# GpSimd adds the keys' two rotary products, and the keys' cosine product moves ahead of the score maximum

### What is the reference?

```python
def layer(x, l):                                   # six layers, x is 2048 x 128
    x = attn_layer(shift_tokens(x), Wqkv[l], q_scale[l], k_scale[l], Wo[l]) + x
    x = ffn_layer(shift_tokens(x), ln_g[l], ln_b[l], W1[l], b1[l], W2[l], b2[l]) + x
...
def attn_layer(x, Wqkv, qs, ksc, Wo):              # 16 heads of 64, windows of 32 tokens
    qkv = x @ Wqkv
    q, k, v = jnp.split(qkv, 3, -1)
    ...
    q = l2norm(q) * qs
    k = l2norm(k) * ksc
    freqs, scale = rotary_tables(n)
    cos, sin = (jnp.cos(freqs), jnp.sin(freqs))
    q = q * cos * scale + rotate_half(q) * sin * scale
    inv = 1.0 / scale
    k = k * cos * inv + rotate_half(k) * sin * inv
    out = local_attention(q, k, v)
    ...
    return out @ Wo
```

### What was edited?

GpSimd gets a new instruction per tile, the sum of the keys' cosine and sine products, behind its two sine products and thus ahead of the power of the next tile. VectorE keeps the queries' sum alone. Its cosine product of the keys moves from behind the queries' sum to a place behind the clamp and ahead of the score maximum and subtraction. All sizes and all results stay the same.

```diff
--- before.py
+++ after.py
@@ -1157,6 +1157,11 @@
                         g.wait_ge(added[p], done(n - 1))
                         sine_product(g, p, s)
 
+                    def add_keys(n):
+                        g.wait_ge(cos_done[1], done(n))
+                        g.wait_ge(sin_done[1], done(n))
+                        g.tensor_tensor(prod_c[1][:], prod_c[1][:], prod_s[1][:], ALU.add).then_inc(added[1], 1)
+
                     def ffn_power(f):
                         g.wait_ge(f_eps, done(f))
                         g.tensor_tensor(frstd[:], frstd[:], minus_half[:, 0:4], ALU.pow).then_inc(f_rstd, 1)
@@ -1176,6 +1181,7 @@
                                 make_table(n, l, tile_at(c, k, 0), parity(k, 0))
                                 sines(n, 1, parity(k, 0))
                                 sines(n, 0, parity(k, 0))
+                                add_keys(n)
                             for m in outputs_at(l, c, k):
                                 power3(g, m)
 
@@ -1219,10 +1225,10 @@
                                         tab[s][:, 2 * p, :].unsqueeze(1).broadcast_to([P, HEADS, DIM_HEAD]),
                                         ALU.mult).then_inc(cos_done[p], 1)
 
-                    def add_products(n, p):
-                        v.wait_ge(cos_done[p], done(n))
-                        v.wait_ge(sin_done[p], done(n))
-                        v.tensor_tensor(prod_c[p][:], prod_c[p][:], prod_s[p][:], ALU.add).then_inc(added[p], 1)
+                    def add_queries(n):
+                        v.wait_ge(cos_done[0], done(n))
+                        v.wait_ge(sin_done[0], done(n))
+                        v.tensor_tensor(prod_c[0][:], prod_c[0][:], prod_s[0][:], ALU.add).then_inc(added[0], 1)
 
                     def soft_in(n):
                         v.wait_ge(sc_full, done(n))
@@ -1316,6 +1322,8 @@
                                 sums(n, 0)
                                 sums(n, 1)
                                 clamp(n)
+                            if 1 in on:
+                                cosines(n - 1, 1, parity(k, 1))
                             if joins(l, c) and k == 0:
                                 divide_pair(v, 4 * LATE + 2)
                                 take_back(v, LATE)
@@ -1325,9 +1333,7 @@
                             if 2 in on:
                                 soft_in(n - 2)
                             if 1 in on:
-                                add_products(n - 1, 0)
-                                cosines(n - 1, 1, parity(k, 1))
-                                add_products(n - 1, 1)
+                                add_queries(n - 1)
                             if joins(l, c) and k == 1:
                                 take_rows(v, LATE).then_inc(y_made, 1)
                             if k == 3 and 1 in fed:
```

### What does the profiler show before the change?

One profiled execution on the slowest core, in us unless ns is written; L12 is line 12 of the kernel. 1 busy time (PEld: TensorE's weight loads), 2 busy tenths in 40 slices (PEclk: granted clock), 3 DMA queues, 4 the chain that ended last, 5 costly groups with the idle time before them and its releaser, 6 DMA issues. The chain is left out here.

```text
span 2166.9 us, 66488 instructions
## 1 busy us (share of the span) xinstructions
PE 2057.4 (95%) x27540; PEld 1246.3 (58%) x27540; DVE 1941.1 (90%) x2648; ACT 1661.6 (77%) x2046; POOL 1146.1 (53%) x506
## 2 busy tenths in 40 slices
PE   7999999996899999999999999999999999999985
PEld 3433333332566666666666666666666666666663
DVE  7799999634999999999999999999999999999984
ACT  2456565684778888888888888888888888888873
POOL 2100000004676676677667767766766776776650
PEclk8899999998999999999999999999999999999998
DMA  5111200000111111112111111111211111111111
GB/s 145 31 34 34 81 9 7 2 1 25 31 51 31 51 51 41 42 32 60 45 37 49 34 51 53 39 42 31 60 50 39 34 41 51 51 51 31 31 31 30
DMA packets 55009, 88.77 MB, mean 41 GB/s; under 512 B 16373, under 2 KB 37683, under 8 KB 54707
## 3 DMA queue, kind: packets, MB, share of 16 engines
q1 hardware_dynamic: 54707, 84.46, 14.0%
HBM read 29.51 MB, written 4.19 MB: 16 GB/s over the span
## 5 line engine op out<-in xcount | busy, mean ns | idle before, releaser
L1056 POOL TENSOR_TENSOR prod_s<-qk_n,tab 128x1024 f32<-128x1024 f32 x192 | 450.7, 2370 | 474.0 <-DVE qk_n L1211 474.0
L1501 PE MATMUL pj<-wqkv_sb,xs 128*128 128x512 f32 x1152 | 566.9, 615 | 11.6 <-ACT xs L1360 4.7
L1151 POOL TENSOR_TENSOR rnorm<-ssum,minus_half 128x32 f32<-128x32 f32 x96 | 521.2, 5430 | 10.9 <-issue 9.3
L705 ACT ACTIVATE probs<-st 128x1024 f32<-128x1024 f32 (+3 forms) x320 | 273.7, 894 | 172.0 <-PE st L792 90.6
L625 DVE TENSOR_REDUCE mpart<-sc 128x1 f32<-128x512 f32 (+3 forms) x560 | 337.6, 668 | 34.0 <-PE sc L770 16.3
L1501 PEld LDWEIGHTS pj<-wqkv_sb,xs 128*128 128x128 f32 x1152 | 197.0, 191 | 168.8 <-issue 153.2
L1225 DVE TENSOR_TENSOR prod_c<-prod_c,prod_s 128x1024 f32<-128x1024 f32 x192 | 235.0, 1224 | 3.5 <-POOL prod_s L1056 0.2
L1218 DVE TENSOR_TENSOR prod_c<-qk_n,tab 128x1024 f32<-128x1024 f32 x192 | 234.6, 1222 | 4.0 <-POOL tab L1144 0.7
L1371 ACT ACTIVATE squares<-pj 128x1024 f32<-128x1024 f32 x192 | 197.4, 1028 | 40.4 <-PE pj L1501 40.4
L1199 DVE TENSOR_REDUCE ssum<-squares 128x16 f32<-128x1024 f32 x192 | 224.6, 1211 | 2.9 <-ACT squares L1371 2.9
L1510 PEld LDWEIGHTS tb<-ident,prod_c 128*128 128x128 f32 x1536 | 176.9, 141 | 72.6 <-issue 62.2
(11 more groups left out here) (158 smaller groups left out, 3627.9 us busy)
## 6 DMA issues: line engine op xcount, KB each, us to landing
v_odd<-v_even SPq DMA_DIRECT2D x96, 384.0 KB, 3.5
v_odd<-v_even SPq DMA_DIRECT2D x96, 128.0 KB, 3.4
wqkv_sb<-in_L_ffn_Wqkv_dram SPq DMA_DIRECT2D x18, 512.0 KB, 3.6
q_rows<-q_parts SPq DMA_DIRECT2D x48, 96.0 KB
k_rows<-k_parts SPq DMA_DIRECT2D x9, 384.0 KB
wo_sb<-in_L_ffn_Wo_dram SPq DMA_DIRECT2D x6, 512.0 KB, 4.3
rot<-const_rot_dram SPq DMA_DIRECT2D x1, 2048.0 KB, 11.0
w_sb<-in_L_ffn_W_dram SPq DMA_DIRECT2D x6, 341.0 KB
```

The source lines that it names most:

```text
L705: a.activation(probs[n % 2][:, 2 * r:2 * r + 2, off:BANK], st_bank[r][:, :, off:BANK], ACT.Exp, scale=float(DK) ** -0.5).then_inc(exp_done ...
L1056: eng.tensor_tensor(dst[:, :, ::-1, :], src, table.broadcast_to([P, HEADS, 2, DIM_HEAD // 2]), ALU.mult).then_inc(sin_done[p], 1)
L1151: g.tensor_tensor(rnorm[:].rearrange("p k h -> p (k h)"), ssum[:].rearrange("p k h -> p (k h)"), minus_half[:, 0:2 * HEADS], ALU.pow).then ...
L1501: last = pe.matmul(pj[:, r * BANK:(r + 1) * BANK], xs[s][:], wqkv_sb[:, cols], start=True, stop=True)
```

### What were the times without the change?

| what | value |
| --- | --- |
| time, median of 3 runs | 2167.08 us (2164.88 to 2168.9) |
| time of the profiled execution | 2168.69 us |
| its span | 2166.9 us |
| TensorE busy, whole span | 2057.4 us (95%) |
| VectorE busy, whole span | 1941.1 us (90%) |
| ScalarE busy, whole span | 1661.6 us (77%) |
| GpSimd busy, whole span | 1146.1 us (53%) |
| one addition of products, VectorE (L1225), x192 | 1224 ns |
| one cosine product, VectorE (L1218), x192 | 1222 ns |
| one sine product, GpSimd (L1056), x192 | 2370 ns |
| one power, GpSimd (L1151), x96 | 5430 ns |

### What did the forecast say?

The loop between GpSimd and VectorE was taken as the bound: 16.3+17.0+17.0+19.1 = 69.4 us a chunk, 3.5 us more, 84 us over 24 chunks, about 2251 us; with a few us for the table 2254 us, range 2225 to 2285.

### What happened to the run time?

Slower: a run takes 15.7% more time than it did.

| | before | after |
| --- | --- | --- |
| time, median | 2167.99 us (2164.88 to 2172.09, 4 runs) | 2507.42 us (2504.58 to 2509.36, 4 runs) |
| ratio of after to before | | 1.1567, 95% interval 1.1548 to 1.1587 |
| span of the profiled execution | 2166.9 us | 2502.8 us |
| VectorE busy | 90% | 82% |
| GpSimd busy | 53% | 57% |

The change made the kernel slower by 339 us, 3.5 us for each of the 96 tiles. Forecast were 2254 us.

A forecast was written before the change was run, and what follows sets the result against it.

The forecast's parts named there:

- VectorE is full, GpSimd has slack.: In the layers VectorE hardly waits, GpSimd idles about 5 us a tile; 1.22 us leaves VectorE, 2.37 us goes to GpSimd.
- The loop of the two engines gets longer than VectorE's work was.: Sines, addition, power, VectorE's normalisations, next sines: a four-tile chunk becomes 69.4 us, 3.5 us more, 84 us over 24 chunks.
- The slot of the feed-forward's power: Fourth tile of a chunk, where VectorE needs the feed-forward power (1.01 us) behind the long power: 19.1 us from sines to sines.
- The slot behind it: A tile of the chunk with a hidden product of about 0.7 us inside the 16.3 us loop: 17.0 us.
- what the table delays: GpSimd's table, also behind the power, may hold up the first cosine in some tiles by some tenths; a few us added.
- The keys' cosines are ready in time.: Sums, clamp and keys' cosine end about 3.8 us after the second normalisation, before the 4.7 us of GpSimd's sines do.
- The power takes 5.43 us.: GpSimd's power in the two-engine loop, taken at 5.43 us plus a 0.1 us hand-over.

### Why was the prediction wrong?

**Main cause.** The change put VectorE work with two SBUF inputs where it meets GpSimd work in time, twice in each tile: of the two instructions the one that starts second is held up by the other (a "hold"). Both meetings lie in the loop that the two engines form: GpSimd's sine products, addition and power, VectorE's normalisations, and the next sines. The keys' cosine, moved in front of the maximum, starts beside the sines and takes 3.36 us instead of 1.22, so that the addition starts 1.16 us late. The queries' sum starts 0.06 us ahead of the power, which takes 6.44 us instead of 5.43. Replacing the keys' cosine by an instruction of the same size with one input in PSUM brought the changed kernel from 2507.4 to 2370.0 us; replacing the queries' sum in the same way as well brought it to 2308.3 us. So the two meetings, with what follows from them, are 199 of the 339 us. The loop bears this out: four tiles took 80.3 us in the changed kernel and 71.7 us with both replaced, 8.6 us less, and 1.16 and 1.01 us in each of four tiles make 8.7. The other 140 us remain with the addition's 2.35 us in a loop that had less slack than it takes.

**"VectorE is full, GpSimd has slack."** True of busy time, and the forecast rightly did not take the 1.22 us off VectorE as a gain. VectorE's busy share fell from 90% to 82% while the kernel became slower, and the time in which the keys' cosine was held counts as busy in it.

**"The loop of the two engines gets longer than VectorE's work was."** Right in direction and mechanism, and short in size. The forecast had 69.4 us for a chunk of four tiles against 65.9, which gave 84 us over the run. With the two holds removed the trace shows 71.7 us a chunk (from one feed-forward power to the next, 1152.51 to 1224.21), 2308 us in all, so 140 us in place of 84. The slot of the feed-forward's power came out at 19.04 us against 19.1 forecast. The slot behind it was 1.7 us longer than forecast (18.66 instead of 17.0), because VectorE waited 2.49 us for the first gelu of ScalarE; a first normalisation that meets GpSimd's table of the rotary factors (1.68 us instead of 1.22, in the two slots that follow) is most of the rest. The forecast allowed a few us in all for what the table delays.

**"The keys' cosines are ready in time."** This is the step that failed. The forecast let the keys' cosine take 1.22 us and end before the sines do. It took 3.36 us and ended 1.07 us after them, and the addition started 1.16 us after the sines: 111 us in 96 tiles. Replaced by an instruction with one input in PSUM, it saved 137 us. With the cosine moved alone, both sums on VectorE and nothing added to GpSimd, the kernel took 2367.4 us, 200 us over before, with the cosine at 3.37 us. Place alone is not it: in the same place with one input in PSUM the instruction took 1.23 us. Shared data are not it: on two tables that the sine products do not read it took 3.27 us and the kernel 2501.7 us.

**"The power takes 5.43 us."** This term of the forecast's loop failed too, for the same reason. It took 6.31 us in the mean. With the queries' sum moved behind the softmax denominators it was 5.44 us again. That kernel took 2628.8 us all the same: the queries came late to TensorE, and VectorE's waits for the output projection behind them grew from 44.9 to 145.1 us in all. With both the keys' cosine and the queries' sum replaced, the power took 5.44 us and the kernel 2308.3 us, 62 us less than with the keys' cosine replaced alone.

**It could have been read before.** The trace of the kernel before has both kinds of meeting, in small. GpSimd's table takes 0.73 us in some tiles and 1.64 us in others. These are a long one and what VectorE did beside it, from the timelines of GpSimd and of VectorE:

```profile
1194.03 1.64 POOL L1144 TENSOR_TENSOR tab<-rot,qk_scales 128x256 f32<-128x256 f32 x1
```
```profile
1193.86 1.23 DVE L1245 TENSOR_TENSOR wprobs<-ssx,wrden 128x1024 f32<-128x1024 f32 x1
1195.00 0.28 DVE L1250 TENSOR_TENSOR Z<-ub,Y 128x128 f32<-128x128 f32 x1
1195.20 1.55 DVE L1211 TENSOR_TENSOR qk_n<-yrow,rnorm 128x1024 f32<-128x1024 f32 x1
```

The probabilities (two SBUF inputs) started first, at 1193.86, and the table waited for their end at 1195.09. The normalisation started at 1195.20 while the table ran to 1195.67, and took 1.55 us where others take 1.22. The sines do not show it, since before the change only sums, clamp and the two score instructions ran beside them, none with two large SBUF inputs. A mean of 1162 ns for an instruction that takes 730 ns alone was the sign to look for.

The power meets such work before the change as well, but as the first of the two. This is the queries' sum beside the power that starts at 1155.26 and takes 5.43 us, in the kernel before:

```profile
1155.40 1.23 DVE L1225 TENSOR_TENSOR prod_c<-prod_c,prod_s 128x1024 f32<-128x1024 f32 x1
```

It starts 0.14 us behind the power and neither is stretched; after the change it starts 0.06 us ahead of the power, and the power is held for 1.0 us.

By the Trainium skill ("SBUF — State Buffer", section "Who interferes with whom") a VectorE instruction with two SBUF inputs contends with a GpSimd instruction that reads SBUF, and one with at most one SBUF input does not (outside VectorE's 2-port modes). By the section "SBUF: two separate sides" of the same page of the Trainium skill, whichever of the two starts first blocks the other for its whole length. The traces agree for the sines (3.36 us with two SBUF inputs, 1.23 us with one), for the addition (2.08 us with two, 1.23 us with one) and for the table (1.55 and 1.68 us). They differ for the power: it runs 5.44 us, and in the kernel with the late queries' sum two VectorE instructions with two SBUF inputs ran inside it in 1.16 and 1.21 us (1218.15 and 1219.23, the power from 1215.59 to 1221.03). The power is held at its start but does not hold VectorE to its end.

**What stays open.** The two holds were priced by replacing instructions with ones of the same size that compute something else, a comparison in place of a product or a sum; no run kept the operation and moved only its input to PSUM. The 137 and 62 us contain what follows from them at TensorE and ScalarE, which the runs do not separate. Nor do they split the 140 us that remain between the addition, the new order on VectorE and the meeting with the table. The addition on GpSimd with the keys' cosine left in its old place was not run.

### What carries over to other kernels?

Before work is moved beside another engine, list what runs on VectorE with two SBUF inputs and what runs on GpSimd at the same moment: a 1.2 us product became 3.4 us, and an instruction of the same size with one input in PSUM stayed at 1.2 us. A group of instructions whose mean is over what one takes alone can mark such a meeting already in the kernel before. When an engine full of work hands a piece to an idle one, add up the loop through both for each kind of tile: here, with 2.35 us more in the loop and neither of the two meetings, the kernel was still 140 us slower, although the other engine had been 53% busy.

### What did the runs show of the hardware?

- A VectorE product of 128x1024 with two SBUF inputs that starts during GpSimd's sine product ends about 1.1 us after it, 3.36 us instead of 1.22; with one input in PSUM 1.23 us.
- The end of such a product follows the end of the sines: started 0.37 us later, it took 3.00 us.
- It works both ways: GpSimd's power, started 0.06 us behind VectorE's sum of 1.21 us, took 6.44 us instead of 5.43. Started first, by 0.14 us or more, the power let such sums run inside it in 1.16 to 1.23 us.
- In the layers of the changed kernel TensorE was busy 511.8 of 600 us (600 to 1200 us) at a granted clock of 0.95, before the change 587.4 us at 1.00: the windows are

```profile
600.00:1200.00 600.00, 511.84 (x7551) 341.30 (x7550) 508.13 (x518) 421.94 (x518) 427.78 (x158) 0.95 0.13 36
```
```profile
600.00:1200.00 600.00, 587.43 (x9129) 400.34 (x9127) 577.66 (x675) 517.71 (x636) 418.34 (x156) 1.00 0.15 43
```

of after and of before (busy us of TensorE, weight loads, VectorE, ScalarE, GpSimd, then the clock, DMA share and GB/s). TensorE also idled more there; the clock's own share of the loss was not measured. In the kernel with both instructions replaced the granted clock from 1000 to 1500 us was 1.00, as before the change, so the 140 us that remain there do not come from it.
